# Graph attention layer: products with the values by four tiles of 512 columns in place of two tiles of 256, the rest of each batch two steps later

### What does this kernel compute?

```python
Wh = jnp.einsum('bnf,fo->bno', h, W)                # the values
a1, a2 = (a[:Fout, 0], a[Fout:, 0])
s1 = Wh @ a1
s2 = Wh @ a2
e = s1[:, :, None] + s2[:, None, :]
e = jnp.where(e >= 0, e, ALPHA * e)                 # leaky relu, ALPHA = 0.2
e = jnp.where(adj_matrix[None] == 0, -jnp.inf, e)
attention = jax.nn.softmax(e, axis=-1)
h_prime = jnp.einsum('bij,bjo->bio', attention, Wh)
...
x = _layernorm(x + h_prime, axis=-1)
```

### What does the change do?

The products are made for four tiles at once: 512 columns, eight matmuls in all, two in each of four steps, from step 5 of the batch to step 4 of the next. All 512 columns of psO are then one result, copied by one ACT instruction (`quad`). The transposes back, the rows, the residual sum, the statistics, the refinement and the norm move two steps later (half 1 of a batch now reaches into the batch after the next). The order of the uses of psB is turned about to match: `x_back` of half 1 at step 0, the score row at step 1, `back` at steps 2 and 6, the values at steps 3, 4 and 5. The last batch stays with pairs in steps 3 to 7 and beyond; in its steps 3 and 4 PE therefore makes a pair's products as well as those of the batch before.

```diff
+        VALUES_AT = (3, 4, 5)
...
-        def pair_bank(last, i):
-
-            if last and i in (1, 2):
-                return psS[0][:, (i - 1) * HN:(i - 1) * HN + 2 * P]
-            return psO[:, i % 2 * 2 * P:(i % 2 + 1) * 2 * P]
+        def pair_bank(i):
+
+            return (psS[0][:, 0:2 * P], psS[0][:, HN:HN + 2 * P], psO[:, 0:2 * P], psS[0][:, 0:2 * P])[i]
...
-                    if k.prev and r == 0:
-                        pe.wait_ge(A["ot_done"], b * 4 - 2)
...
-                        back(b - 1, 0)
+                    if k.nxt and r == 0:
+                        pe.wait_ge(A["xt_ok"], b * 2 + 3)
+                        x_back(1 - p, 1)
                     if k.nxt and r == 1:
-                        if k.prev:
-                            pe.wait_ge(A["y0_ok"], b * 2 - 1)
-                        else:
-                            pe.wait_ge(A["xt_ok"], b * 2 + 3)
-                        x_back(1 - p, 1)
-                    if k.nxt and r == 2:
                         pe.wait_ge(A["xt_ok"], b * 2 + 4)
...
-                    if k.prev and r == 4:
+                    if k.prev and r == (0 if k.index == B else 2):
+                        pe.wait_ge(A["ot_done"], b * 4 - 2)
...
+                        back(b - 1, 0)
+                    if k.nxt and r in VALUES_AT:
+                        n = VALUES_AT.index(r)
+                        if n:
+                            pe.wait_ge(A["hn_ok"], b * 3 + 3 + n)
+                        else:
+                            pe.wait_ge(A["xt_ok"], b * 2 + 4)
+                            if k.prev:
+                                pe.wait_ge(A["y0_ok"], b * 2 - 1)
+                        values_and_scores(range(3 * n, min(3 * n + 3, NT)))
+                    if k.prev and r == 6:
                         pe.wait_ge(A["ot_done"], b * 4)
...
                         back(b - 1, 1)
...
+                    if k.index != B and (k.prev and r <= 4 or k.cur and k.nxt and r >= 5):
+                        u = (r - 5) % NT
+                        quad, j = u // 4, u % 4
+                        bb, q = (b, p) if r >= 5 else (b - 1, 1 - p)
+                        if j == 0:
+                            pe.wait_ge(A["pt_done"], bb * 16 + 8 * quad + 8)
+                            if quad:
+                                pe.wait_ge(A["ot_done"], bb * 4 + 2)
+                            else:
+                                pe.wait_ge(A["hn_ok"], b * 3 + 3)
+                                if k.prev:
+                                    pe.wait_ge(A["ot_done"], bb * 4)
+                        for m in (2 * j, 2 * j + 1):
+                            mm = nc.tensor.matmul(psO[:], hN[:, q, m, 0:C], PT[:, quad, m, :], start=(m == 0),
+                                                  stop=(m == NT - 1))
+                        if j == 3:
+                            mm.then_inc(A["pv_done"], 2)
...
+            def quad(b, i):
+
+                act.wait_ge(A["pv_done"], b * 4 + 2 * i + 2)
+                nc.scalar.copy(OT[:, i, :], psO[:]).then_inc(A["ot_done"], 2)
...
-                    if k.cur and r in (5, 7):
-                        pair(b, (r - 5) // 2, k.index == B - 1)
-                    if k.prev and r in (1, 3):
-                        pair(b - 1, 2 + r // 2, k.index == B)
+                    if k.prev and r in (1, 5) and k.index != B:
+                        quad(b - 1, r // 5)
+                    if k.index == B - 1 and r in (5, 7):
+                        pair((r - 5) // 2)
+                    if k.index == B and r in (1, 3):
+                        pair(2 + r // 2)
...
-                    if k.prev and r in (2, 6):
-                        ln_exp(b * 2 - 2 + r // 6, r // 6)
+                    if k.before_prev and r == 0 and k.index != B:
+                        ln_exp(b * 2 - 3, 1)
+                    if k.prev and r == (2 if k.index == B else 4):
+                        ln_exp(b * 2 - 2, 0)
...
+                    if k.index == B and r == 0:
+                        ln_exp(b * 2 - 3, 1)
+                    if k.prev and r in (2, 6) and k.index != B:
+                        rows(b - 1, r // 6)
+                    if k.nxt and r == 0:
                         x_turned(b * 2 + 4, 1)
...
-                    if k.prev and r in (3, 7):
-                        h = r // 7
-                        dve.wait_ge(A["res_ok"], b * 2 - 1 + h)
-                        half_stats(dve, A, Y, b * 2 - 2 + h, h)
+                    if k.before_prev and r == 1:
+                        dve.wait_ge(A["res_ok"], b * 2 - 2)
+                        half_stats(dve, A, Y, b * 2 - 3, 1)
+                    if k.prev and r == 5:
+                        dve.wait_ge(A["res_ok"], b * 2 - 1)
+                        half_stats(dve, A, Y, b * 2 - 2, 0)
...
-                    if k.before_prev and r == 0:
+                    if k.before_prev and r == 2:
                         half_refine(dve, A, b * 2 - 3, 1)
-                    if k.prev and r == 4:
+                    if k.prev and r == 6:
                         half_refine(dve, A, b * 2 - 2, 0)
...
-                    if k.before_prev and r == 1:
+                    if k.before_prev and r == 3:
                         half_norm(k.b * 2 - 3, 1)
-                    if k.prev and r == 5:
+                    if k.prev and r == 7:
                         half_norm(k.b * 2 - 2, 0)
...
-            prep = {1: (1,), 2: (2, 3), 3: (5,), 4: (6, 7)}
+            prep = {1: (0,), 2: (1, 3), 3: (4,), 4: (5,), 5: (7,)}
...
-            l3(Batch(B, B // 2, 0, B), (0,))
+            l3(Batch(B, B // 2, 0, B), range(3))
```

More of the change, by code:

```diff
@@ L642, in body @@
                             tr.then_inc(A["tr_done"], 1)
-                    if k.prev and r == 0:
-                        pe.wait_ge(A["ot_done"], b * 4 - 2)
-                        if k.nxt:
-                            pe.wait_ge(A["xt_ok"], b * 2 + 3)
-                        elif k.cur:
-                            pe.wait_ge(A["hn_ok"], b * 3 + 3)
-                        else:
-                            pe.wait_ge(A["y0_ok"], b * 2 - 2)
-                        back(b - 1, 0)
-                    if k.nxt and r == 1:
-                        if k.prev:
-                            pe.wait_ge(A["y0_ok"], b * 2 - 1)
-                        else:
-                            pe.wait_ge(A["xt_ok"], b * 2 + 3)
-                        x_back(1 - p, 1)
-                    if k.nxt and r == 2:
+                    if k.nxt and r == 0:
+                        pe.wait_ge(A["xt_ok"], b * 2 + 3)
+                        x_back(1 - p, 1)
+                    if k.nxt and r == 1:
                         pe.wait_ge(A["xt_ok"], b * 2 + 4)
@@ L668, in body @@
                         mm.then_inc(A["sb_ps"], 1)
-                    if k.prev and r == 4:
+                    if k.prev and r == (0 if k.index == B else 2):
+                        pe.wait_ge(A["ot_done"], b * 4 - 2)
+                        if k.nxt:
+                            pe.wait_ge(A["xt_ok"], b * 2 + 4)
+                        else:
+                            pe.wait_ge(A["y0_ok"], b * 2 - 2)
+                        back(b - 1, 0)
[4 more added lines that the diff above has]
+                        else:
+                            pe.wait_ge(A["xt_ok"], b * 2 + 4)
+                            if k.prev:
+                                pe.wait_ge(A["y0_ok"], b * 2 - 1)
+                        values_and_scores(range(3 * n, min(3 * n + 3, NT)))
+                    if k.prev and r == 6:
                         pe.wait_ge(A["ot_done"], b * 4)
                         if k.nxt:
-                            pe.wait_ge(A["hn_ok"], b * 3 + 4)
+                            pe.wait_ge(A["hn_ok"], b * 3 + 6)
                         else:
@@ L675, in body @@
                         back(b - 1, 1)
[L676 to L680, removed]
+                    if k.after_next and r == 7:
+                        pe.wait_ge(A["x_in"][p], k.n * 16 + 32)
+                        if k.prev:
                             pe.wait_ge(A["y0_ok"], b * 2)
                         else:
-                            pe.wait_ge(A["hn_ok"], b * 3 + 3 + n)
-                        values_and_scores(range(3 * n, min(3 * n + 3, NT)))
@@ L685, in body @@
-                    if k.after_next and r == 7:
-                        pe.wait_ge(A["x_in"][p], k.n * 16 + 32)
-                        pe.wait_ge(A["hn_ok"], b * 3 + 6)
-                        x_back(p, 0)
-                    if k.cur and r >= 3 or k.prev and r <= 2:
+                            pe.wait_ge(A["hn_ok"], b * 3 + 6)
+                        x_back(p, 0)
+                    if k.index != B and (k.prev and r <= 4 or k.cur and k.nxt and r >= 5):
[6 more added lines that the diff above has]
+                                pe.wait_ge(A["ot_done"], bb * 4 + 2)
+                            else:
```

(72 more changed lines are left out.)

### Where does the old version spend its time?

The page is one execution under the profiler, slowest core; times in us unless marked ns, Lnnn a source line. Parts: engine busy times, 40 slices in busy tenths (PEclk is TensorE's granted clock), DMA queues, the critical chain, the costliest instruction groups (busy, mean ns, idle before and its releaser), DMA issues.

```text
span 794.3 us, 13225 instructions
## 1 busy us (share of the span) xinstructions
PE 752.1 (95%) x3654; PEld 558.1 (70%) x3654; DVE 616.9 (78%) x1587; ACT 571.0 (72%) x1245; POOL 242.3 (30%) x295
## 2 busy tenths in 40 slices
PE   6799999999999999999997889999899999999986
PEld 4566666767666667888545567667698888888875
DVE  3667787778777866777787978653899999999995
ACT  6868786877778684665763953561699998989884
POOL 0100000000000010000202652192458786878661
PEclk9999999999999999999999999999999999999999
DMA  8630110101000000000000000010000110110001
GB/s 291 223 106 1 54 54 0 53 0 53 0 26 26 1 0 1 0 0 1 0 1 0 0 2 1 1 53 28 27 1 14 52 44 14 53 40 27 14 28 40
DMA packets 22990, 26.44 MB, mean 33 GB/s; under 512 B 1184, under 2 KB 18848, under 8 KB 22944
## 3 DMA queue, kind: packets, MB, share of 16 engines
q1 hardware_dynamic: 22944, 25.90, 9.6%
HBM read 17.50 MB, written 4.19 MB: 27 GB/s over the span
## 4 chain that ended last, share of the span: by engine, by line
PE 37%; DVE 11%; ACT 7%; issue 5%; POOL 1%; DVEq 0%; ACTq 0%; POOLq 0%
PE psO L707 8%; PE psS L1142 7%; PE psS L1227 6%; PE psT L640 4%; PE psS L1173 3%; ACT H L1344 2%; DVE arena L829 2%; DVE arena L822 2%; ACT arena L1346 1%; PE psS L666 1%; PE psB L624 1%; PE psT L1152 1%; ACT arena L788 1%; ACT arena L730 1%; DVE bnst L1551 1%
## 5 line engine op out<-in xcount | busy, mean ns | idle before, releaser
L355 PE MATMUL psO<-arena 128*128 128x512 f32 x256 | 120.2, 593 | 0.0
L707 PE MATMUL psO<-arena 128*128 128x256 f32 x480 | 113.6, 380 | 0.7 <-ACT arena L756 0.7
L471 ACT COPY arena<-psT 128x512 f32<-128x512 f32 x128 | 68.7, 589 | 54.9 <-PE psT L339 54.7
L707 PEld LDWEIGHTS psO<-arena 128*128 128x128 f32 x480 | 87.1, 190 | 13.3 <-issue 3.8
L829 DVE CUSTOM_DVE_ANT_0 arena<-arena,G 128x1024 f32<-128x1024 f32 x64 | 95.0, 1484 | 0.0
L1003 POOL TENSOR_SCALAR negmax<-rowmax 128x1 f32<-128x1 f32 x64 | 12.7, 199 | 268.2 <-DVE rowmax L551 268.2
L545 DVE SCALAR_TENSOR_TENSOR arena<-psS,G 128x1024 f32<-128x1024 f32 x64 | 77.8, 1216 | 20.1 <-PE psS L306 19.3
L551 DVE CUSTOM_DVE_ANT_0 arena<-psS,arena 128x1024 f32<-128x1024 f32 x64 | 78.4, 1225 | 11.2 <-DVE arena L545 8.6
L730 ACT ACTIVATE arena<-arena,negmax 128x1024 f32<-128x1024 f32 x64 | 75.3, 1177 | 16.0 <-DVE negmax L829 15.8
L476 ACT ACTIVATE arena<-arena,negmax 128x1024 f32<-128x1024 f32 x64 | 74.4, 1163 | 2.9 <-POOL negmax L1003 2.9
L640 PE MATMUL psT<-ident,arena 128*128 128x128 f32 x512 | 67.4, 275 | 6.0 <-ACT arena L788 3.9
(11 more groups left out here) (201 smaller groups left out, 1513.9 us busy)
## 6 DMA issues: line engine op xcount, KB each, us to landing
arena<-xt_dram SPq DMA_DIRECT2D x8, 512.0 KB, 4.5
X<-adj_dram SPq DMA_DIRECT2D x4, 1024.0 KB, 10.8
X<-adjt_dram SPq DMA_DIRECT2D x4, 1024.0 KB, 8.2
X<-x_dram SPq DMA_DIRECT2D x8, 512.0 KB, 3.8
arena<-X SPq DMA_DIRECT2D x8, 512.0 KB, 2.9
out_dram<-arena SPq DMA_DIRECT2D x15, 256.0 KB, 2.3
out_dram<-arena SPq DMA_DIRECT2D x2, 128.0 KB, 1.8
wl2S<-wl_dram SPq DMA_DIRECT2D x1, 192.0 KB, 9.1
```

The source lines that it names most:

```text
L355: mm = nc.tensor.matmul(psO[:], hN[:, q, m, 0:C], PT[:, hq, m, :], start=(m == 0), stop=(m == NT - 1))
L707: mm = nc.tensor.matmul(o, hN[:, q, m, 0:C], PT[:, pair // 2, m, pair % 2 * 2 * P:(pair % 2 + 1) * 2 * P], start=(m == 0), stop=(m == NT - 1))
```

### What were the times without the change?

| what | value |
|---|---|
| median of 3 runs | 796.71 us (796.15 to 797.25) |
| the profiled execution | 796.08 us, span 794.3 us |
| busy over the span: PE / DVE / ACT / POOL | 95% / 78% / 72% / 30% |
| last layer in steady state, 690 to 715 us: PE / DVE / ACT / POOL busy of 25.00 us | 24.57 / 23.98 / 22.37 / 19.06 us |
| first batch of the last layer, 560 to 590 us: PE busy of 30.00 us | 26.64 us |
| end, 765 to 794.3 us: PE / DVE / ACT busy of 29.30 us | 20.52 / 19.44 / 17.08 us |
| granted TensorE clock over the execution | 0.995 of full speed |
| one group of eight transposes (L640) in the chain of waits | 0.87 us |
| copy of 256 columns from psO on ACT (L756), median | 383 ns |
| copy of 512 columns from psO on ACT (L485, first layer), median | 586 ns |

### What was expected?

The prediction took TensorE as the bound, busy 24.57 of 25 us, with VectorE close behind. Winning 2.4 us at six joins, with the ends cancelling but for 0.1 us, it gave 794.2 us, range 791.0 to 798.0.

### Faster or slower?

The kernel needs nearly the same time, 0.47% more.

The changed kernel takes 800.21 us (median of 5 runs, 799.19 to 800.68) beside 796.28 us (5 runs, 795.72 to 797.25) of the kernel before: ratio 1.0047, 95% interval 1.0034 to 1.006. It is slower by about 3.9 us. The profiled execution took 800.21 us with a span of 798.5 us, 4.2 us more than the span of before.

What follows compares the result with a forecast made beforehand.

Steps and rivals of the forecast that it cites:

- the two ends: First and last batch, where products move: gains and losses taken as cancelling but for 0.1 us.
- six joins of batches: Where one batch meets the next: 0.4 us of a 0.6 us wait won at each, 2.4 us in all.
- the wait that was named: At batch joins, transposes of x wait for ScalarE's rows: four times in 100 us, 2.5 us in total.
- Same matmul time per step: TensorE's products: two of 512 columns take 1.72 us, four of 256 take 1.73 us, so no step gets shorter.
- The way to a slower kernel that was named: Last batch's steps 3 and 4 carry 4.33 us each on TensorE: 799.2 us; slower by over 0.2% given 0.23.
- The late half in front of the last rows: In the last batch, that half's statistics, refinement and norm precede the rows at 781.44 and delay the last rows at 787.70.
- a stop of VectorE for the residual sum: In the last batch, VectorE's and ScalarE's stop for the batch before (statistics after 1.16 us idle) goes away.

### Why the forecast of 794.2 us was wrong: the two ends do not cancel, and the late entrance is carried to the end

The forecast stood on two steps: 2.4 us won at six joins of batches, and two ends that cancel but for 0.1 us. The second failed most. The ends cost 4.6 us in the traces: about 2.0 us at the entrance, 1.5 us in the last batch and 1.1 us behind its last exponential. Of the first step, 1.4 us were won in place of 2.4, and not by the wait that was named. The measured loss is 3.9 us by the medians (interval 1.0034 to 1.006 of 796.3 us); the traces give 3.2 us from the last sum of VectorE ahead of the layer on.

- **The main cause, missed altogether: the entrance.** The forecast counted what TensorE gains and loses inside the batches. It never followed the list of preparatory steps, where the transposes of x for the second batch moved behind one more block of matmuls of the layer before. Their ScalarE copy came 3.4 us later than before, counted from VectorE's last sum ahead of it, and the logarithm, the refinement on VectorE and the first row minimum stood behind it. VectorE waited 2.76 us for the logarithm and exponential, and the second batch began 2.0 us late (2.90 us between the two traces, of which 0.94 us stood there before the entrance). With the step of those transposes put back ahead of the block, and nothing else, the changed kernel took 797.51 us (1.0014 of the kernel before, not 1.0047); with that step alone moved behind the block, the kernel before took 798.29 us (1.0025, interval 1.0015 to 1.0034). That is 2.0 to 2.6 us by the medians, of the 3.9 us lost. In the traces the four kernels with the late step lost 1.96 to 2.03 us from VectorE's sum to the second batch, and the two changed kernels with the step put back 0.13 us or less.
- **Why copy and logarithm could not pass each other.** The Trainium skill, page "PSUM — Partial Sum Buffer", section "Engine vs sequencer instructions", says that the queues of ScalarE and VectorE are strict FIFO. The trace agrees: the statistics were ready at 557.84 us, ScalarE was idle for 4.19 us, and the logarithm began at 561.10 us, after the copy.
- **That the bound engine would absorb the late start was tested, and it did not.** With the late entrance alone, the kernel before lagged by 2.88 us at the second batch, 2.92 at the fifth and 3.0 at the end. 0.85 us of each stood ahead of the layer; the rest, 2.0 us and more, is the entrance, and it was not made up.
- **2.4 us from six joins of batches, 0.4 us each: not by that wait.** From 650 to 735 us a batch takes 27.35 us (mean of three) and took 27.24 us. The transposes of x at step 0 no longer wait for ScalarE's rows, but those at step 7 now do: four times in 100 us as before, the matmuls 1.9 us in all where it was 1.5, the weight loads 2.7 where it was 2.5. That the two sets of rows only change places with the two sets of transposes could be read off the diff. The traces do show 1.4 us won from the second to the last batch, almost 2 us of it up to the fifth and some lost again; what earned it was not tried, the shorter copies of ScalarE included. So that the term has the right sign does not speak for its mechanism.
- **Same matmul time per step: right.** Four records of 512 columns take 1.72 us, as eight of 256 took 1.73 us.
- **The way to a slower kernel that was named, two heavy steps of 4.33 us in the last batch: near in time (799.2 us), wrong in cause.** With 2.6 us of those products left out the kernel took 799.14 us, and the last exponential started at 780.64 us, against 780.69 us with them. From the first to the last exponential of the last batch 1.3 us were lost without them and 1.5 us with them. The timeline points at VectorE and ScalarE: with the products out, ScalarE waited 1.35 us for a minimum, and the rows (1.15 us) that formerly came two steps earlier stand ahead of the last exponential. That these two make the 1.5 us is read from the timeline and was not tried.
- **The late half in front of the last rows: it costs, as the forecast said, but nothing cancels it.** The forecast let it cancel against a stop of VectorE for the residual sum that goes away. That stop moved with the half: the statistics waited 1.16 us for GpSimd before and 3.75 us after, though VectorE stood still for 3.50 us at nearly the same place before (it waited for the transposes back). The late half costs 1.1 us behind the last exponential; with it set aside the stretch was 16.7 us in two kernels, as before, instead of 17.8. The store that the edit also freed had held the last rows for only 0.25 us, which points at the order on VectorE, but the two were not tried apart. In the medians (799.27 us with it set aside, 797.25 with the entrance put back as well) its worth is within the scatter.

### What carries over to other kernels?

When steps of a pipeline are renumbered, follow each moved instruction into the program of every engine that consumes it, above all at the entrance, where the new stage is interleaved with the end of the one before: a copy that waits also holds what stands behind it for another purpose. Before counting a wait as won, look for the pair that now has the old order; a shift of everything by two steps keeps most pairs as they were. Do not count on a tightly bound stage to make up a delay at its start: here it was paid in full at the end. And before two traces are compared mark by mark, take the lag just ahead of the first instruction that the change can reach: what stands there already is not the change's.

### What did the runs show of the hardware that was not expected?

TensorE's granted clock fell to half after the longer gap at the entrance. TensorE sat idle for 2.87 us in the changed kernel; its timeline then shows eight transposes in 1.97 us, and later ones in 1.04 us:

```profile
572.98 1.97 PE L639 MATMUL psT<-ident,arena 128*128 128x128 f32 x8 [2.87 <-DVE X L1577]
...
577.13 1.04 PE L639 MATMUL psT<-ident,arena 128*128 128x128 f32 x8
```

The windows of the changed kernel (us, busy us of PE, PEld, DVE, ACT, POOL with counts, granted clock, DMA share, GB/s) give 0.52 of full speed, the lower level of 1.2 GHz for nearly all of the stretch:

```profile
572.90:576.20 3.30, 3.22 (x10) 2.44 (x11) 3.01 (x11) 2.61 (x5) 0.76 (x2) 0.52 0.01 2
```

In the kernel before, after 1.54 us idle at the same place, the clock stayed at 1.00 (570 to 574 us). It was the same in the experiments: 0.50 to 0.54 after 2.88 to 4.23 us idle in the three with the late entrance, 1.00 after 1.16 and 1.17 us idle in the two with the step put back. It cost nothing that can be seen: the lag of the exponentials was 2.91 us at the second tile of the first batch (572.73 against 569.82 us) and 2.90 us at the first tile of the second batch.

Executions also differ ahead of the layer that the change touches. The granted clock was 0.83 of full speed from 20 to 30 us and 0.77 from 420 to 435 us in the profiled execution of the changed kernel, and 1.00 and 0.89 in that of the kernel before; by 555 us they were 0.94 us apart, though the layers up to there are the same in both. With the entrance put back the two figures were 1.00 and 0.77, and that execution was 0.16 us ahead of the kernel before; so the clock differs along with the scatter, but that it makes all of it is not shown.
